# ScalarE's table load moved to the front, products of zeros at other places, and the last unit handled by half pairs

## What was changed

In the head, ScalarE's program runs its first Gelu on a dummy tile (which loads the table) before all DMA issues but one, and one of its loads of the second unit moves behind `beta`. TensorE's program gets one product of zeros after each of the MLP's first two steps; of the three products behind the constants' product two now stand ahead of it. In the last unit all four pairs are mixed, moved and stored by halves of positions, in the order `LAST`; six halves are moved by ScalarE and the last two by VectorE; `mix_first` and `evacuate_first` are gone.

```diff
--- before.py
+++ after.py
@@ -35,6 +35,8 @@
 CK = 80
 MLP_PARTS = {"condt": NS, "w0": D, "w1": D, "w2": KE, "b0": 1, "b1": 1, "fside": 1, "cw": C, "b2": KE}
 MLP_COLS = sum(MLP_PARTS.values())
+
+LAST = (0, 0), (2, 0), (0, 1), (2, 1), (1, 0), (3, 0), (1, 1), (3, 1)
 
 SHARE_PARTS = {"eye": P, "turn": RO, "same": CG, "parity": 2, "pairs": NP}
 SHARE_COLS = sum(SHARE_PARTS.values())
@@ -158,14 +160,11 @@
             return yps[:, 2 * BANK * (1 - sh):2 * BANK * (1 - sh) + 2 * BANK].rearrange(
                 "p (i h f) -> p h i f", i=2, h=2)[:, 0]
 
-        def z_first(o):
-
-            return zps[:, BANK * o:BANK * o + 2 * BANK].rearrange("p (c f) -> p c f", c=2)
-
         def z_half(o, i):
 
-            return (yps, zps)[i][:, BANK * (o - 1):BANK * (o - 1) + 2 * BANK].rearrange(
-                "p (c h f) -> p h c f", c=2, h=2)[:, 0]
+            bank, at = {(0, 0): (zps, 0), (2, 0): (yps, 2), (0, 1): (zps, 2), (2, 1): (zps, 0),
+                        (1, 0): (yps, 0), (3, 0): (yps, 2), (1, 1): (zps, 2), (3, 1): (zps, 0)}[o, i]
+            return bank[:, BANK * at:BANK * at + 2 * BANK].rearrange("p (c h f) -> p h c f", c=2, h=2)[:, 0]
 
         def out_last(o):
 
@@ -221,14 +220,11 @@
             for u in range(NU - 4, NU - 1):
                 for o in range(PR):
                     store(u, o)
-            for o in (0, 2):
-                sp.wait_ge(z_act, o + 2)
-                sp.dma_start(z_rows(NU - 1, o), out_last(o)).then_inc(z_out[o], 16)
-            for o, i, made, n in ((1, 0, z_act, 5), (1, 1, z_dve, 1), (3, 0, z_act, 6), (3, 1, z_dve, 2)):
-                sp.wait_ge(made, n)
+            for n, (o, i) in enumerate(LAST):
+                sp.wait_ge(z_act if n < 6 else z_dve, n % 6 + 1)
                 sp.dma_start(z_rows(NU - 1, o)[:, H * i:H * i + H], out_half(o, i)).then_inc(z_out[o], 16)
             for o in range(PR):
-                sp.wait_ge(z_out[o], 16 * NU + 16 * (o % 2))
+                sp.wait_ge(z_out[o], 16 * NU + 16)
 
         @block.gpsimd
         def _(pool):
@@ -318,15 +314,14 @@
                                      (yps, zps)[a][:, 2 * BANK * i:2 * BANK * i + 2 * BANK], ACT.Copy).then_inc(agg_out, 1)
 
             act.dma_start(wraw[0:C], conv_w).then_inc(w_in, 16)
+            act.wait_ge(zeroed, 1)
+            nc.scalar.activation(warm[:], warm[:], ACT.Gelu)
             act.dma_start(mixw, mix_w).then_inc(mix_in, 16)
             load(0, 0)
-            act.wait_ge(zeroed, 1)
-            nc.scalar.activation(warm[:], warm[:], ACT.Gelu)
-            load_block(1, 1, 0)
             act.wait_ge(mlp_in, 16)
             act.wait_ge(mm, 1)
             nc.scalar.activation(h1, sps[:, 0:NS], ACT.Gelu, bias=b0s).then_inc(act_mlp, 1)
-            load_block(1, 1, 1)
+            load_block(1, 1, 0)
             act.wait_ge(mm, 2)
             nc.scalar.activation(h2, sps[:, NS:2 * NS], ACT.Gelu, bias=b1s).then_inc(act_mlp, 1)
             act.wait_ge(soft, 1)
@@ -334,6 +329,7 @@
                                  accum_out=esum[:]).then_inc(act_mlp, 1)
             act.wait_ge(beta_mm, 1)
             nc.scalar.activation(beta[0:C], gps[0:C, 0:NS], ACT.Identity, bias=fsides[0:C]).then_inc(beta_made, 1)
+            load_block(1, 1, 1)
             act.wait_ge(share_in, 16)
             act.wait_ge(mm, 4)
             for o in range(RO):
@@ -375,25 +371,15 @@
             act.wait_ge(gam_cut, NU)
             act.wait_ge(turned, NU)
 
-            def evacuate_first(o, c):
-                nc.scalar.activation(
-                    out_last(o).rearrange("p (i c j q) -> p c i j q", i=2, c=2, q=PH)[:, c],
-                    z_first(o)[:, c].rearrange("p (q i j) -> p i j q", q=PH, i=2),
-                    ACT.Identity, bias=gamu[1][:, o:o + 1]).then_inc(z_act, 1)
-
             def evacuate_half(o, i):
                 nc.scalar.activation(
                     out_half(o, i).rearrange("p (c j q) -> p c j q", c=2, q=PH),
                     z_half(o, i).rearrange("p c (q j) -> p c j q", q=PH),
                     ACT.Identity, bias=gamu[1][:, o:o + 1]).then_inc(z_act, 1)
 
-            for o in (0, 2):
-                act.wait_ge(last_mixes, 1 + o // 2)
-                for c in range(2):
-                    evacuate_first(o, c)
-            for o in (1, 3):
-                act.wait_ge(last_mixes, 3 + o // 2)
-                evacuate_half(o, 0)
+            for n, (o, i) in enumerate(LAST[:6]):
+                act.wait_ge(last_mixes, n + 1)
+                evacuate_half(o, i)
 
         @block.vector
         def _(dve):
@@ -493,11 +479,11 @@
             last_columns(1)
             last_natural(1)
             dve.wait_ge(gam_cut, NU)
-            for n, o in enumerate((1, 3)):
-                dve.wait_ge(last_mixes, 5 + n)
+            for n, (o, i) in enumerate(LAST[6:]):
+                dve.wait_ge(last_mixes, 7 + n)
                 nc.vector.tensor_scalar(
-                    out_half(o, 1).rearrange("p (c j q) -> p c j q", c=2, q=PH),
-                    z_half(o, 1).rearrange("p c (q j) -> p c j q", q=PH),
+                    out_half(o, i).rearrange("p (c j q) -> p c j q", c=2, q=PH),
+                    z_half(o, i).rearrange("p c (q j) -> p c j q", q=PH),
                     gamu[1][:, o:o + 1], None, ALU.add).then_inc(z_dve, 1)
 
         @block.tensor
@@ -569,17 +555,6 @@
                                 start=b == 0, stop=b == NT - 1)
                 last.then_inc(last_conv, 1)
 
-            def mix_first(o):
-
-                for c in range(2):
-                    rows = slice(C * c, C * c + C)
-                    for s in range(2):
-                        last = nc.tensor.matmul(
-                            z_first(o)[C * s:C * s + C, c].rearrange("p (n j) -> p n j", j=NJ), mixv[1][rows, 2 * o + s],
-                            ynat[1][rows, o // 2, :, :, s].rearrange("p q i j -> p (q i) j"),
-                            start=True, stop=True)
-                last.then_inc(last_mixes, 1)
-
             def mix_half(o, i):
 
                 for c in range(2):
@@ -587,7 +562,7 @@
                     for s in range(2):
                         last = nc.tensor.matmul(
                             z_half(o, i)[C * s:C * s + C, c].rearrange("p (n j) -> p n j", j=NJ),
-                            mixv[1][rows, 2 * o + s], ynat[1][rows, o // 2, :, i, 2 + s],
+                            mixv[1][rows, 2 * o + s], ynat[1][rows, o // 2, :, i, 2 * (o % 2) + s],
                             start=True, stop=True)
                 last.then_inc(last_mixes, 1)
 
@@ -635,8 +610,10 @@
             pe.wait_ge(mlp_in, 16)
             nc.tensor.matmul(sps[:, 0:NS], w0s, condt, start=True, stop=True).then_inc(mm, 1)
             nc.tensor.matmul(gps[0:C, 0:NS], cws, condt, start=True, stop=True).then_inc(beta_mm, 1)
+            keep_on(1)
             pe.wait_ge(act_mlp, 1)
             nc.tensor.matmul(sps[:, NS:2 * NS], w1s, h1, start=True, stop=True).then_inc(mm, 1)
+            keep_on(1)
             pe.wait_ge(oned, 1)
             pe.wait_ge(act_mlp, 2)
             nc.tensor.matmul(sps[:, 2 * NS:2 * NS + KE], h2, w2s, start=True, stop=False)
@@ -648,8 +625,11 @@
                              start=True, stop=True).then_inc(mm, 1)
             keep_on(3)
             aggregates()
+
+            pe.wait_ge(agg_out, 1)
+            keep_on(2)
             output_constants()
-            keep_on(3)
+            keep_on(1)
             pe.wait_ge(w_sum, 1)
 
             pe.wait_ge(agg_out, 2)
@@ -682,23 +662,28 @@
             mix(NU - 2, 0, 3)
             conv_last(1)
             pe.wait_ge(mixv_made, 4 * NU)
+            pe.wait_ge(last_nat, 1)
+
+            pe.wait_ge(z_made, 8 * NU - 10)
+            mix_half(0, 0)
+
+            pe.wait_ge(last_cols, 2)
+            mix_half(2, 0)
             pe.wait_ge(last_nat, 2)
 
-            pe.wait_ge(z_made, 8 * NU - 10)
-            mix_first(0)
-
             pe.wait_ge(z_made, 8 * NU - 8)
-            mix_first(2)
+            mix_half(0, 1)
+
+            pe.wait_ge(z_act, 1)
+            mix_half(2, 1)
             pe.wait_ge(last_nat, 3)
-
             pe.wait_ge(last_cols, 4)
             mix_half(1, 0)
+            pe.wait_ge(z_act, 2)
             mix_half(3, 0)
             pe.wait_ge(last_nat, 4)
-
-            pe.wait_ge(z_act, 2)
+            pe.wait_ge(z_act, 3)
             mix_half(1, 1)
-
             pe.wait_ge(z_act, 4)
             mix_half(3, 1)
```

## The computation

```python
# layer 0: grouped convolution (4 groups, 9 taps, padding 4), plus a per-sample constant
out = lax.conv_general_dilated(x, weight, (1,), [(4, 4)], feature_group_count=4)
x = x + out + einsum('nd,od->no', cond, c_weight)[:, :, None] + fside[None, :, None]
# layer 1: an MLP on cond gives the attention over 8 experts, which mixes 8 matrices per sample
h = gelu(cond @ W0 + b0); h = gelu(h @ W1 + b1)
att = softmax(h @ W2 + b2)
agg_w = einsum('bk,koi->boi', att, weight[..., 0]); agg_b = att @ bias_k
x = x + einsum('boi,bih->boh', agg_w, x) + agg_b[:, :, None]
```

## The kernel as it stood

| what | value |
|---|---|
| median of 3 runs | 248.54 us (248.18 to 249.06) |
| the profiled execution's own time | 249.11 us |
| its span | 247.3 us |
| TensorE busy | 237.3 us, 96% of the span |
| VectorE busy | 220.3 us, 89% |
| ScalarE busy | 126.6 us, 51% |
| granted TensorE clock by fortieths of the span, in tenths | 9689 and then 9 throughout |

### Profiler output for the unedited kernel

One profiled execution on the slowest core, in us unless ns is written; L12 is line 12 of the kernel. 1 busy time (PEld: TensorE's weight loads), 2 busy tenths in 40 slices (PEclk: granted clock), 3 DMA queues, 4 the chain that ended last, 5 costly groups with the idle time before them and its releaser, 6 DMA issues.

```text
span 247.3 us, 5763 instructions
## 1 busy us (share of the span) xinstructions
PE 237.3 (96%) x2162; PEld 103.9 (42%) x2162; DVE 220.3 (89%) x113; ACT 126.6 (51%) x208; POOL 10.4 (4%) x36
## 2 busy tenths in 40 slices
PE   6799999999999999999999999999999999999991
PEld 4643334344344444444444444444444444444530
DVE  1075899999999999999999999999999999999582
ACT  2457007374535456383645445373745446263772
POOL 1325000000000000000000000000000000000000
PEclk9689999999999999999999999999999999999999
DMA  7998566999999999999999999999999997444448
GB/s 189 307 326 240 152 125 191 258 312 365 357 322 268 359 263 383 249 380 238 334 294 292 327 256 378 247 388 239 362 273 322 298 281 293 170 170 172 171 184 328
DMA packets 28555, 68.39 MB, mean 277 GB/s; under 512 B 3184, under 2 KB 3568, under 8 KB 28544
## 3 DMA queue, kind: packets, MB, share of 16 engines
q1 hardware_dynamic: 19104, 50.98, 62.3%
q10 hardware_dynamic: 9440, 17.26, 26.5%
HBM read 34.67 MB, written 33.55 MB: 276 GB/s over the span
## 4 chain that ended last, share of the span: by engine, by line
PE 91%; DVE 3%; ACTq 2%; ACT 1%; issue 1%; DVEq 0%
PE yps L528 64%; PE zps L551 21%; PE yps L608 3%; DVE ynat L433 2%; ACTq L285 2%; PE yps L565 1%; PE zps L577 1%; DVE ycol L424 1%; PE yps L509 0%; PE yps L623 0%; PE yps L588 0%; ACT mixt L317 0%; DVE xin L498 0%; PE zps L588 0%; ACT L324 0%
## 5 line engine op out<-in xcount | busy, mean ns | idle before, releaser
L528 PE MATMUL yps<-xph,wraw 64*64 64x512 f32 x1512 | 169.0, 589 | 0.0
L303 ACT ACTIVATE zout<-zps,gamu 128x512 f32<-128x512 f32 x120 | 72.7, 688 | 95.3 <-PE zps L551 75.6
L528 PEld LDWEIGHTS yps<-xph,wraw 64*64 64x64 f32 x1512 | 67.5, 132 | 94.0 <-issue 94.0
L424 DVE STREAM_TRANSPOSE ycol<-yps 128x1024 f32<-128x1024 f32 x63 | 75.2, 1224 | 7.0 <-PE yps L528 5.4
L402 DVE STREAM_TRANSPOSE xph<-xin 128x4160 f32<-128x4160 f32 (+2 forms) x17 | 71.7, 4220 | 5.1 <-DMA xin<-in_x 5.1
L433 DVE STREAM_TRANSPOSE ynat<-ycol 128x4096 f32<-128x4096 f32 x15 | 66.7, 4446 | 1.1
L551 PE MATMUL zps<-ynat,mixv 64*64 64x512 f32 x480 | 57.8, 589 | 0.3 <-DVE ynat L433 0.3
L312 ACT ACTIVATE mixv<-mixt 64x256 f32 (+1 forms) x64 | 42.4, 663 | 1.4 <-ACT mixt L317 0.2
L551 PEld LDWEIGHTS zps<-ynat,mixv 64*64 64x64 f32 x480 | 21.6, 133 | 29.9 <-issue 29.6
L608 PE MATMUL yps<-zout 128*128 128x256 f32 x26 | 10.4, 566 | 1.3 <-POOL zout L243 1.3
L241 POOL COPY gamu<-gam 128x4 f32 (+1 forms) x16 | 2.9, 188 | 199.9 <-ACT zout L303 191.8
(11 more groups left out here) (56 smaller groups left out, 34.8 us busy)
## 6 DMA issues: line engine op xcount, KB each, us to landing
out<-zout SPq DMA_DIRECT2D x60, 512.0 KB, 6.2
xin<-in_x SPq DMA_DIRECT2D x64, 258.0 KB, 7.2
xin<-in_x ACTq DMA_DIRECT2D x64, 258.0 KB, 7.4
out<-xin SPq DMA_DIRECT2D x2, 512.0 KB, 2.7
out<-xin SPq DMA_DIRECT2D x4, 256.0 KB, 3.0
mlps<-in_mlp SPq DMA_DIRECT2D x1, 233.5 KB, 2.8
wraw<-in_conv_w ACTq DMA_DIRECT2D x1, 208.0 KB, 3.7
zout<-in_const_w SPq DMA_DIRECT2D x1, 160.0 KB, 9.3
```

What stands on the lines that cost most here:

```text
L303: nc.scalar.activation(zout[:, o].rearrange("p (i c j q) -> p c i j q", i=2, c=2, q=PH)[:, c], zps[:, at:at + BANK].rearrange("p (q i j) - ...
L424: nc.vector.transpose(ycol[:, :, :, :, :, g].rearrange("p i s j q c -> p (i s j) q c"), yps[:, 2 * BANK * (g % 2):2 * BANK * (g % 2) + 2 * ...
L528: last = nc.tensor.matmul(yps[C * c:C * c + C, at:at + BANK].rearrange("p (s f) -> p s f", s=S // 2), wsum[rows, b, g], xph[slot][rows, g, ...
```

## Forecast, written ahead of the run

The prediction took TensorE, busy nearly without a gap between the head and the last unit, as the bound, so gains at both ends add: 248.5 - 1.4 (head) - 0.8 (tail) = 246.3 us, range 245.4 to 247.7.

## Measured

The kernel needs nearly the same time, 0.42% less.

| | kernel before | changed kernel |
|---|---|---|
| median | 248.76 us (22 executions, 248.18 to 249.50) | 247.61 us (22 executions, 246.76 to 249.32) |
| ratio to before, 95% interval | | 0.9958 (0.9945 to 0.9971) |
| profiled execution, its own time and span | 249.11 us, 247.3 us | 248.76 us, 247.0 us |

The 22 times of the changed kernel lie in two groups: 14 from 246.76 to 247.90 us (median 247.25) and 8 from 248.49 to 249.32 us (median 248.66), and each of those 8 has a mean granted clock of 0.993, while the 14 have 0.994 to 1.000. The mean does not say where in the execution the clock was low, so it supports the grouping only in part. The profiled execution belongs to the 8.

A forecast was written before the change was run, and what follows sets the result against it.

The forecast's parts named there:

- Time won before the first convolution lasts: Between head and last unit: TensorE is busy nearly without a gap, so earlier gains last and the last unit's add.
- The table first brings the first Gelu about 1.1 us forward: Head, ScalarE: loading Gelu's table before the DMA issues starts the first Gelu, at 6.11 us before, about 1.1 us earlier.
- the attention comes 3 us earlier than can be used: Head: attention comes some 3 us earlier, more than usable, since the first input's transposition ends at 17.54 us.
- six products: Head, TensorE in the MLP's waits: six products of zeros take 2.93 us at clock 0.5, 1.46 us at full clock.
- The first convolution starts at 17.7 us: End of the head: the first convolution starts at about 17.7 us, 1.7 us earlier than before.
- 0.2 to 0.4 us of the head start goes in waits for VectorE, 1.4 us stays: First units: of 1.7 us earlier start, 0.2 to 0.4 us goes in waits for VectorE; 1.4 us counted as gain.
- The way to slower: Before the first convolution: TensorE waits about 1 us, clock halves for some 6.8 us, costing 3.4 us; chance of slower 0.06.
- The tail gains 0.8 us: Last unit: with half pairs the last store issue begins at about 243.0 us instead of 243.8, gaining 0.8 us.
- The sum: Whole kernel: 248.5 - 1.4 - 0.8 = 246.3 us, from the gains in head and last unit.
- the head's term: Head: the first convolution's earlier start, less waits for VectorE in the first units, gains 1.4 us.

## Review

### Why the prediction was wrong

**The main cause of the measured outcome.** The change gains about 1.0 us at the end and on average next to nothing in the head, where 1.4 us were forecast. In the head, a full-clock execution keeps only about 0.5 us of its earlier start, because TensorE then waits for VectorE and for the inputs, and in 8 of 22 executions half clock in the first convolution costs about 1.4 us more. With the last unit's half pairs alone the ratio was 0.9961 (0.9943 to 0.9980; 0.97 us); with the head's part alone it was 0.9991 (0.9971 to 1.0010); both together give 0.9958. From the second unit's convolution to the end of the span both traced kernels with the old last unit took 217.1 us and all six with the new took 216.1 us.

**Time won before the first convolution lasts, and adds to the tail's.** Right from the second unit on, by the same numbers: nothing between the second unit and the last gave back or took anything. Wrong inside the first unit, as told below.

**The table first brings the first Gelu about 1.1 us forward, and the attention comes 3 us earlier than can be used.** Right. Gelu started at 5.16 instead of 6.11 us, and the mixed matrices' products at 11.32 instead of 14.64. With the zeros in the MLP the profiled execution stayed at full clock there (six records of zeros in 1.56 us instead of 2.93; the prediction calls them six products, but they are three, two records each, and each added product took 0.60 or 0.70 us). Whether the zeros did it is not settled: without them the clock was at half from 8.4 to 11.9 us in one trace and stayed up in another. None of it decides the time: the kernel without the MLP's two products of zeros had a median of 247.69 us beside 247.61.

**The first convolution starts at 17.7 us.** It can: in one trace, with ScalarE's issues for the second input put back to their old places, it started at 17.75. But it starts 0.26 us after the first input's transposition, which follows the landing of the first input, and the prediction took that landing from one execution. In eight profiles the transposition started between 12.98 and 14.08 us, with both orders of the issues; in the changed kernel's it was 13.88, and the convolution started at 18.65.

**0.2 to 0.4 us of the head start goes in waits for VectorE, 1.4 us stays.** This term failed, and with it most of the head's error: about 0.9 of the forecast 1.4 us are missing even in the 14 faster executions. With the second input's issues put back, it was 1.05 us in an execution whose convolution started 1.61 us earlier than before: only 0.56 us reached the second unit. (No execution of the changed kernel's faster group was traced; that it loses its time in the same way is argued from this trace and from the kernel without the MLP's zeros.) VectorE's program has the transposition of the first result behind that of the second input, and that input was there at 20.2 to 20.7 us in the five traces with the new head that show it, not at 19.37 as in the one execution read. 20.30 + 2.38 us for the input and 1.2 us for the first result end at 23.9 us, and the convolution's third group, which needs the first result moved away, started at 23.96 though the first had started at 17.75. Without the MLP's zeros the same sum gives 20.65 + 2.38 + 1.2 = 24.2, and the third group started at 24.31, from a first at 18.52. Before, with a start at 19.36, the third group was wanted only at 24.6 us (19.36 + 10.55 / 2), so the same late input cost nothing: in the trace of the half pairs alone the second input's transposition starts at 20.17 and the second unit still at 30.20. With the first result's transposition moved ahead of the second input's, in the kernel without the MLP's zeros, the trace has no such wait, and the ratio went from 0.9960 to 0.9932 (median 247.69 to 246.86 us), intervals overlapping.

**The way to slower: the clock falls just before the convolution, at a chance of 0.06, and costs 3.4 us.** What the prediction describes happens, but its frequency and its size were wrong. It was traced in the changed kernel (clock 0.50 from about 18.1 to 21.5 us, the first unit's convolution 11.93 us long instead of 10.55) and with the head's part of the change alone. 8 of the changed kernel's 22 executions lie some 1.4 us above the others, with the same mean clock as the traced one; that they had the fall at the same place is inferred from this and from the size, since only one of them was traced. The stretch at half clock was half as long as the 6.8 us that the prediction carried over from the stretch in the MLP, and the convolution ran in only part of it. By these numbers 14/22 of the executions with a head gain of about 0.5 us (247.25 - 248.76 + 1.0) and 8/22 with a loss of about 0.9 us (248.66 - 248.76 + 1.0) cancel, in line with the ratio of 0.9991 for the head's part alone. That the waits of TensorE let the clock fall is supported, not settled: with those waits filled by more zeros none of 7 executions took more than 247.78 us, but in one trace (no zeros in the MLP, first result's transposition ahead) TensorE waited 1.46 us before the convolution and the clock stayed at 1.00. What besides the waits decides it was not isolated. The traces show one candidate, which was not tested: in the two traces with the fall TensorE had come to full pace near 4.4 us, in three of the four traces of the new head without it near 7 us.

The Trainium skill, in "TensorE: Matmul & The Clock Gate", section "What's actually happening", has the clock set by how busy the array has lately been, with 1.2 GHz as the level of an idle one. The traces here agree with the two levels: 8 records of a convolution take 1.98 us at a granted clock of 0.50 and 1.09 us at 1.00.

**The tail gains 0.8 us.** Right in kind, and measured 1.0. With the half pairs alone, the first store is issued at 238.45 instead of 240.15 us and the last issue ends 1.03 us earlier (243.41 beside 244.44). In the changed kernel the gap of about 1 us in the transfers closes, and the smaller pieces at 352 to 401 GB/s cost little against the 393 to 426 of the larger ones before.

**The sum.** 1.4 + 0.8 us were forecast, about 0.0 + 1.0 measured. What failed is the head's term: the 0.2 to 0.4 us for waits for VectorE were 1.05 us where it could be read, and the fall of the clock, held for a rare case, came in 8 of 22 executions.

### What to carry to other kernels

When a chain is shortened, follow the next program that takes its result, too: here an engine that works in order stood in front of a transfer that had not landed, and in one trace 1.05 of 1.61 us of an earlier start were lost behind it. Read the landing of a transfer from more than one execution before a sum leans on it. Here an earlier start that left TensorE waiting went with a fall of the clock in some executions only, so look at the single times and not only at the median.

### What the runs showed of the hardware

**The granted clock in the rows says nothing until its first recorded change.** In the trace of the kernel with the half pairs alone the record has 1.00 throughout the head, and yet TensorE's rows there have

```profile
9.19 2.93 PE L583 MATMUL yps<-zout 128*128 128x256 f32 x6
...
12.34 2.37 PE L583 MATMUL yps<-zout 128*128 128x256 f32 x6
```

six records of zeros in 2.93 us, as in the kernel before at a granted clock of 0.50, where at full clock they take 1.46 to 1.56. The array ran at half pace from its first product until near 14 us. In other traces the first records of zeros are slow too under a recorded 1.00 (eight in 3.4 to 3.8 us, where six take 1.46 at full pace). The MLP's first product, at 4.5 to 4.9 us, took 0.38 us in three traces, 0.43 in one and 0.63 or 0.64 in four. When the pace first rose differed from execution to execution: near 4.4 us in three traces, near 5 in one, near 7 in three, near 14 in this one.

**When the inputs land varies by about 1 us between executions**, the first 12.98 to 14.08 us and the second 19.37 to 20.65, over both orders of issue that were tried (leaving out the kernel in which VectorE came to the second input late). Moving two of ScalarE's four issues for the second input by 0.4 us and two by 1.7 did not move it (20.27 and 20.30 us, one trace each). The Trainium skill says in "DMA: Bandwidth & Descriptors", section "Issuing engines are not separate DMA queues", that transfers issued by ScalarE and SyncE run on the same 16 engines and interleave; 20.27 beside 20.30 is in line with that. In the changed kernel's trace nearly all transfers are done by about 18.6 us, but a trickle goes on until near 20 us (39 GB/s from 19 to 20 us), and VectorE waits for the last of it. Why one part comes so late was not tried.
